# Trimming the zero padding of the expert block in an eight-element transformer kernel

### Which function is being tuned?

```python
probs = jax.nn.softmax(xf @ gate_w.T, axis=-1)
top_w, top_idx = jax.lax.top_k(probs, TOP_K)
top_w = top_w / jnp.sum(top_w, axis=-1, keepdims=True)
combine = jnp.zeros((T, N_EXPERTS), dtype=xf.dtype).at[rows, top_idx].set(top_w)
h1 = jnp.einsum('td,ehd->teh', xf, w1)
h3 = jnp.einsum('td,ehd->teh', xf, w3)
act = jax.nn.silu(h1) * h3
eout = jnp.einsum('teh,edh->ted', act, w2)
moe_out = jnp.einsum('ted,te->td', eout, combine)
shared = jax.nn.silu(xf @ sw1.T) * (xf @ sw3.T) @ sw2.T
return (moe_out + shared).reshape(bsz, seq_len, dim)
...
x = _layernorm(x + _L1_ffn_ref(x, ...), axis=-1)
```

### Which lines change?

The ninth chunk loses its 64 zero hidden units in the w1 and w3 weights, in the silu, in the multiplication and in the contraction with w2 (w2's own columns stay 128 wide, and its unused rows stay in the transfer). The `spread` product contracts over the 16 rows that hold combine weights in place of 128, of which 112 were zero. So the clearing of `comb_T` on GpSimd and its semaphore go. The expert weights' transfer shrinks from 4480 to 4352 float32 per partition, and the small tiles behind it in `dots` move by 128 columns.

```diff
--- before.py
+++ after.py
@@ -142,7 +142,7 @@
     C_AT, C_N = columns(weight_layout()[1])
     F1_AT, F1_N = columns(dict(w1=HID0, w2=HID0, h1=KC * HID0))
     F2_AT, F2_N = columns(dict(h2=KC * HID0, w3=KC * P))
-    M_AT, M_N = columns(dict(w1=(MC + 1) * P, w3=(MC + 1) * P, w2=(MC + 1) * P, spread=MC * P))
+    M_AT, M_N = columns(dict(w1=MC * P + HID1, w3=MC * P + HID1, w2=(MC + 1) * P, spread=MC * P))
 
     with ExitStack() as ctx:
         def sb(name, shape, dt=F32):
@@ -290,7 +290,7 @@
         silu1 = qT[:, 0:2 * S].rearrange("p (z s) -> p z s", z=2)
         gated = qT[:, 2 * S:4 * S].rearrange("p (z s) -> p z s", z=2)
         acts = vx[:, 0:(MC + 1) * S].rearrange("p (c s) -> p c s", c=MC + 1)
-        comb_T = qT[:, 4 * S:5 * S]
+        comb_T = qT[0:EXPERTS, 4 * S:5 * S]
         logit_m = sb("logit_m", [P, TT])
         def small(z, n):
             return dots[:, M_N + P * z:M_N + P * z + TT * n].rearrange("p (t e) -> p t e", t=TT)
@@ -405,7 +405,6 @@
         og_done = sem("og_done")
         ex_e_done = sem("ex_e_done")
         comb_done = sem("comb_done")
-        comb_zero = sem("comb_zero")
         y_out = sem("y_out")
 
         class Chain:
@@ -1398,7 +1397,6 @@
             @block.gpsimd
             def _(pool):
                 inverse_root(pool, 0)
-                nc.gpsimd.memset(comb_T, 0.0).then_inc(comb_zero, 1)
                 nc.gpsimd.memset(k_stack, 1.0)
                 start_gpsimd(Chain(pool, g_chain), pool)
                 inverse_root(pool, 1)
@@ -1422,12 +1420,13 @@
                 ins.then_inc(o_full, 1)
                 pe.wait_ge(o_free, O.nth("cT"))
                 for k in range(MC + 1):
-                    nc.tensor.matmul(a_bank(("m1", k))[:, :], mw("w1")[:, P * k:P * k + P], xT3[:, :], start=True,
+                    n = P if k < MC else HID1
+                    nc.tensor.matmul(a_bank(("m1", k))[0:n, :], mw("w1")[:, P * k:P * k + n], xT3[:, :], start=True,
                                      stop=True).then_inc(a_full, 1)
-                    nc.tensor.matmul(o_bank(("m3", k))[:, :], mw("w3")[:, P * k:P * k + P], xT3[:, :], start=True,
+                    nc.tensor.matmul(o_bank(("m3", k))[0:n, :], mw("w3")[:, P * k:P * k + n], xT3[:, :], start=True,
                                      stop=True).then_inc(o_full, 1)
                     if k < MC:
-                        nc.tensor.matmul(o_bank(("cb", k))[:, :], mw("spread")[:, P * k:P * k + P], comb_T, start=True,
+                        nc.tensor.matmul(o_bank(("cb", k))[:, :], mw("spread")[0:EXPERTS, P * k:P * k + P], comb_T, start=True,
                                          stop=True).then_inc(o_full, 1)
                 pe.wait_ge(o_free, O.nth(("m3", MC)))
                 pe.wait_ge(stack_in, 16 * 4 * SLOTS)
@@ -1436,7 +1435,8 @@
                     if t == TT - 1:
                         maxima(pe, O, o_bank, 0)
                     for k in range(MC + 1):
-                        ins = nc.tensor.matmul(bank[:, P * t:P * t + P], acts[:, k, P * t:P * t + P], mw("w2")[:, P * k:P * k + P],
+                        n = P if k < MC else HID1
+                        ins = nc.tensor.matmul(bank[:, P * t:P * t + P], acts[0:n, k, P * t:P * t + P], mw("w2")[0:n, P * k:P * k + P],
                                                start=k == 0, stop=k == MC)
                         for i, h in after_product(t, k):
                             rows_scores(o_bank, i, h)
@@ -1452,10 +1452,11 @@
                 act.wait_ge(o_free, O.nth("lg"))
                 nc.scalar.activation(gates_e[:, :, 0:EXPERTS], logits[:, :, :], ACT.Exp).then_inc(ex_e_done, 1)
                 for k in range(MC + 1):
+                    n = P if k < MC else HID1
                     bank = filled(("m1", k))
                     if k >= 2:
                         act.wait_ge(o_free, O.nth(("m3", k - 2)))
-                    nc.scalar.activation(silu1[:, k % 2], bank[:, :], ACT.Silu).then_inc(a_free, 1)
+                    nc.scalar.activation(silu1[0:n, k % 2], bank[0:n, :], ACT.Silu).then_inc(a_free, 1)
 
             @block.vector
             def _(dve):
@@ -1487,13 +1488,13 @@
                 nc.vector.tensor_tensor(comb[:, :, :], comb[:, :, :], rec_e[:, :].unsqueeze(2).to_broadcast([P, TT, EXPERTS]),
                                         ALU.mult).then_inc(comb_done, 1)
                 bank = filled("cT")
-                dve.wait_ge(comb_zero, 1)
-                nc.vector.tensor_copy(comb_T[0:EXPERTS], bank[0:EXPERTS, :]).then_inc(o_free, 1)
+                nc.vector.tensor_copy(comb_T, bank[0:EXPERTS, :]).then_inc(o_free, 1)
                 for k in range(MC + 1):
+                    n = P if k < MC else HID1
                     bank = filled(("m3", k))
                     dve.wait_ge(a_free, A.nth(("m1", k)))
-                    dst = gated[:, k % 2] if k < MC else acts[:, k]
-                    nc.vector.tensor_tensor(dst, bank[:, :], silu1[:, k % 2], ALU.mult).then_inc(o_free, 1)
+                    dst = gated[:, k % 2] if k < MC else acts[0:n, k]
+                    nc.vector.tensor_tensor(dst, bank[0:n, :], silu1[0:n, k % 2], ALU.mult).then_inc(o_free, 1)
                     if k < MC:
                         bank = filled(("cb", k))
                         dve.wait_ge(o_free, O.nth(("m3", k)))
@@ -1597,8 +1598,7 @@
     memv = a["L1_attn_mem_v"].transpose(1, 0, 2).reshape(MEM, H1 * HD1)
     ffn1 = [a["L0_ffn_w1_w"].T, a["L0_ffn_w2_w"].T, chunked(a["L0_ffn_h1_w"].T)]
     ffn2 = [chunked(a["L0_ffn_h2_w"].T), chunked(a["L0_ffn_w3_w"].T)]
-    up = [np.concatenate([a[f"L1_ffn_{n}"].reshape(MC * P, D), a[f"L1_ffn_s{n}"], np.zeros((HID1, D), np.float32)]).T
-          for n in ("w1", "w3")]
+    up = [np.concatenate([a[f"L1_ffn_{n}"].reshape(MC * P, D), a[f"L1_ffn_s{n}"]]).T for n in ("w1", "w3")]
     down = np.concatenate([a["L1_ffn_w2"].transpose(0, 2, 1).reshape(MC * P, D), a["L1_ffn_sw2"].T, np.zeros((HID1, D), np.float32)])
     return {
```

### Where does the old version spend its time?

The page is one execution under the profiler, slowest core; times in us unless marked ns, Lnnn a source line. Parts: engine busy times, 40 slices in busy tenths (PEclk is TensorE's granted clock), DMA queues, the critical chain, the costliest instruction groups (busy, mean ns, idle before and its releaser), DMA issues. The chain is left out here.

```text
span 5026.5 us, 64367 instructions
## 1 busy us (share of the span) xinstructions
PE 3700.9 (74%) x19294; PEld 2129.3 (42%) x19294; DVE 2706.0 (54%) x9842; ACT 2092.7 (42%) x5898; POOL 1385.6 (28%) x3927
## 2 busy tenths in 40 slices
PE   4877588775887768877688766886768767787776
PEld 1335433364334543345433454334543345433553
DVE  2167741677326763267633676336752377523785
ACT  0256412564125641256412663126631266222762
POOL 1034500355003540035401353013530145201452
PEclk6977769877697776977769777697777977778778
DMA  2011210112102121021200212002210022100221
GB/s 83 1 31 21 46 45 1 32 26 50 36 0 34 26 53 30 0 36 26 54 27 0 38 30 50 27 0 41 31 45 27 1 42 32 43 27 7 37 31 45
DMA packets 99762, 152.40 MB, mean 30 GB/s; under 512 B 19518, under 2 KB 86998, under 8 KB 96126
## 3 DMA queue, kind: packets, MB, share of 16 engines
q1 hardware_dynamic: 99326, 147.40, 14.3%
HBM read 65.42 MB, written 9.59 MB: 15 GB/s over the span
## 5 line engine op out<-in xcount | busy, mean ns | idle before, releaser
L669 PE MATMUL pm<-mixin,pre_b 128*128 128x258 f32 (+15 forms) x1088 | 480.0, 565 | 351.6 <-ACT xs L793 170.0
L508 POOL TENSOR_TENSOR rstd<-var,powers 128x4 f32<-128x4 f32 x32 | 32.5, 1016 | 1946.6 <-DVE var L518 1946.6
L682 PE MATMUL pt<-wsc,attn 128*128 128x128 f32 x2560 | 445.8, 334 | 87.9 <-POOL wsc L577 85.8
L617 PE MATMUL pa<-kT,qT 64*128 64x132 f32 (+3 forms) x1024 | 326.9, 533 | 238.5 <-ACT dots L775 127.8
L1062 DVE TENSOR_REDUCE dots<-po 128x1 f32<-128x384 f32 (+3 forms) x374 | 238.4, 642 | 457.6 <-PE po L1048 452.2
L682 PEld LDWEIGHTS pt<-wsc,attn 128*128 128x128 f32 x2560 | 392.1, 236 | 170.8 <-POOL wsc L577 126.6
L1274 ACT ACTIVATE vx<-pa 128x512 f32<-128x512 f32 (+3 forms) x512 | 205.6, 436 | 548.2 <-PE pa L1157 545.9
L802 ACT ACTIVATE ex<-xs,thr 128x420 f32<-128x420 f32 (+12 forms) x624 | 347.7, 560 | 198.4 <-POOL thr L594 147.0
L669 PEld LDWEIGHTS pm<-mixin,pre_b 128*128 128x128 f32 x1088 | 221.8, 250 | 490.4 <-issue 337.9
L860 DVE MAX8 top<-xs 128x8 f32<-128x420 f32 (+15 forms) x384 | 163.3, 434 | 399.6 <-ACT xs L793 399.6
L1165 PE MATMUL pt<-vx,dots 128*32 128x512 f32 (+3 forms) x1024 | 342.4, 484 | 0.0
(11 more groups left out here) (262 smaller groups left out, 8137.8 us busy)
## 6 DMA issues: line engine op xcount, KB each, us to landing
dots<-moe_dram SPq DMA_DIRECT2D x8, 2240.0 KB, 9.3
kT<-parts_dram SPq DMA_DIRECT2D x216, 64.0 KB
dots<-ffn_dram SPq DMA_DIRECT2D x8, 1536.0 KB, 6.9
at<-ffn_dram SPq DMA_DIRECT2D x8, 1280.0 KB, 10.3
mixin<-dots SPq DMA_DIRECT2D x32, 258.0 KB
mixin<-dots SPq DMA_DIRECT2D x32, 242.0 KB
mixin<-dots SPq DMA_DIRECT2D x32, 226.0 KB
parts_dram<-at SPq DMA_DIRECT2D x18, 384.0 KB, 4.7
```

Of the source, the lines that this page charges most:

```text
L617: nc.tensor.matmul(bank_of(("qk", t, 2 * c + odd, z))[:, 0:jn], qT_v[at:at + HD1, c, P * t:P * t + P], kT_v[at:at + HD1, c, j0:j0 + jn], s ...
L669: ins = nc.tensor.matmul(bank[:, 0:jn], pre_b[:, :], mixin[:, m % MIX_SLOTS, j0:j0 + jn], start=True, stop=not last)
L682: ins = nc.tensor.matmul(bank[:, P * k:P * k + P], attn[:, m % A_SLOTS, P * k:P * k + P], wsc[:, m % A_SLOTS], start=True, stop=True)
```

### What were the times without the change?

| what | value |
|---|---|
| time, median of 3 runs | 5038.62 us (5028.31 to 5050.53) |
| the profiled execution's own time | 5028.31 us |
| its span in the trace | 5026.5 us |
| PE busy | 3700.9 us, 74% |
| DVE busy | 2706.0 us, 54% |
| ACT busy | 2092.7 us, 42% |
| POOL busy | 1385.6 us, 28% |
| mean granted TensorE clock | 0.782 |

### Did it help?

The kernel now needs 0.58% more time.

The changed kernel took 5070.81 us (median, 5065.63 to 5072.09) against 5038.62 us before (5028.31 to 5050.53): a ratio of 1.0058, 95% interval 1.0040 to 1.0078. The medians, of five executions each, lie 32 us (0.64%) apart; the ratio is estimated from all of them. The profiled execution took 5064.44 us with a span of 5062.8 us at a mean granted clock of 0.780; before, 5026.5 us at 0.782.

A forecast was written before the change was run, and what follows sets the result against it. The prediction took the block as bound first by the norm on VectorE, then by TensorE's expert products and the w2 sum. 5038.6 - 4.2 - 0.4 gave about 5034 us, 8 times in 10 between 5018 and 5052.

The forecast's parts named there:

- The step that failed: Expert products on TensorE: contracting over 64 or 16 rows was counted as 0, since as many columns stream as before.
- The columns argument: TensorE products: they stream as many columns as before, so contracting over fewer rows was counted as 0.
- The clearing on GpSimd: Norm: without the first clearing of comb_T (0.524 us) it should end 0.52 us earlier in each of 8 passes, 4.2 us.
- The narrower ninth chunk: Ninth chunk's silu and multiplication on VectorE stay as long; narrower operands give almost nothing; halved w2 products would give 7 us.
- narrower weight loads: Expert products on TensorE: these loads overlap other products; with the smaller transfer, 0 to 1 us in all.
- The rival: TensorE drops to the lower clock some 10 us earlier, some 4 us a pass, about 5070 us; slower by over 0.5%: 0.04.

### Why was the prediction wrong?

The forecast was 5034 us, between 5018 and 5052, and no difference that counts; the kernel took 5070.81 us against 5038.62 us before, slower by 0.58% (0.40 to 0.78%).

**The main cause.** The spread product's contraction was cut from 128 rows to 16, between w1 and w3 products over 128 rows. At each step from 128 rows to 64 or fewer, and at each step back, TensorE no longer loaded the next weights under the running product: the first load came after 0.76 us of idle time, in place of 0.24 us, and started together with its product in place of 0.43 us ahead. A chunk (a w1, a w3 and a spread product) has two such steps and took 2.96 us in place of 2.57 us at the full clock. Over 8 chunks and 8 passes, one for each batch element, that is 64 x 0.39 = 25 us. The part of the block from the norm's variance to the first w2 product grew by 30.3 us in all eight passes (343.9 to 374.2). The other 5 us lie where the clock rises: in four passes the second chunk took 4.4 to 4.8 us, partly at the lower level, where none took more than 2.97 us before. At the lower level a pair of steps costs hardly more than at the upper (a chunk of 5.71 us in place of 5.28 us). With that one edit in the kernel before, the time was 5071.76 us and that part 374.0 us. With the rest of the change and a spread product over 128 rows it was 5037.55 us. On the same chip, with nothing changed but the rows of the spread product, it was 5070.11 us over 64 rows and 5039.96 us over 96.

The Trainium skill, "TensorEngine Tiling (Array Packing)", section "Tiling Modes", lists layouts with 128, 64 and 32 rows, and of as many columns, and says that changing the mode drains TensorE. The runs agree: 64 and 16 rows cost alike, and 96, which fits only the layout of 128, makes no load late.

**The step that failed.** The prediction counted 0 for contracting over 64 or 16 rows, because as many columns stream as before. That term was 30 us: 5070.11 us with the spread product over 64 rows against 5039.96 us over 96. The columns argument holds for a product by itself, and the load is hardly shorter either: its median was 184 ns over 16 rows and 190 ns over 128. It leaves out what stands next to the product. The trace of before had the sign of what was at stake: the weight loads started 0.43 us ahead of their products in a stretch where TensorE was busy 24.1 of 24.9 us, so little there could absorb a load that is no longer ahead.

The Trainium skill, "TensorE: Matmul & The Clock Gate", section "LDWEIGHTS (loading the stationary operand)", says that a load's time follows its columns and not its rows. The 184 and 190 ns agree; the lost overlap is a cost beside that time.

The trace of before also showed the step itself. The score products of that kernel contract over 48 rows and stand between products over 128; here are two neighbours in its first w2 sum, a load and its product each, and each load starts together with its product:

```profile
666.66 0.10 PEld L1046 LDWEIGHTS po<-kT 48*128 48x128 bf16 x1 [0.22 <-issue]
666.66 0.39 PE L1046 MATMUL po<-kT 48*128 48x256 bf16 x1
666.98 0.10 PEld L1048 LDWEIGHTS po<-cstb 128*128 128x128 bf16 x1 [0.22 <-issue]
666.99 0.29 PE L1048 MATMUL po<-cstb 128*128 128x128 bf16 x1
```

Counted over the whole trace of before, at weights of 128 columns and where the product ahead was running or had ended within 0.12 us, all 2143 loads at a step between 128 rows and 48, 51 or 64, in either direction, started within 0.02 us of their product. Of the loads over 128 rows behind 128 rows, 7519 of 7544 started further ahead of theirs.

**The clearing on GpSimd: right in the norm, in part lost behind it.** The prediction said that the norm's VectorE operations are held by the two clearings and would end 0.52 us earlier without the first. They did end earlier: the four took 4.08 us in place of 4.55 us in all passes, and the longest went from 3.974 to 3.509 us beside a clearing of 3.511 us. That is 0.47 x 8 = 3.8 us of the forecast 4.2. But the path from the norm's var to the first w1 product summed to 138.1 us after against 137.6 us before. In four of eight passes it took 16.0 us (16.5 before), in the other four 17.9 to 18.7 us (18.4 in three passes before), where the next element's rotary products and the transposes ran more at the lower clock. In the four passes with the gain, variance to first w2 product took 46.6 to 47.0 us; the seven passes alike in the two kernels that only narrowed the spread product took 47.3 to 47.5 us. So the gain passes on where the clock rises alike, and is lost in where it rises otherwise; no run removes the clearing alone.

The Trainium skill, "SBUF — State Buffer", section "Who interferes with whom", tells of a port pair that GpSimd shares with VectorE operations in a two-port mode, which `tensor_scalar` can enter, and that whoever comes first holds for a whole instruction. The 3.509 us beside the 3.511 us agree.

**The narrower ninth chunk: almost nothing, as forecast, but not all of its loads overlap.** Silu and multiplication were hardly shorter (0.59 us and 682 ns on 64 partitions against 0.60 us and 691 ns on 128), and the trimmed chunk with a spread product over 128 rows took 5037.55 us. The prediction had its narrower weight loads overlap other products. The first of w1, a load of 64 columns behind products of 128, did not: it started with its product, after 0.76 us of idle time, which costs some 0.14 us a pass. Its w2 products over 64 rows also step between row counts, yet that sum stayed at 36 to 37 us a pass. Score products over 48 rows stand among them already, with late loads of their own; that this is why nothing was added was not tested.

**The rival: right side, wrong mechanism.** The prediction named about 5070 us as the slow outcome, by an earlier fall of the granted clock. The number was met by coincidence, through the steps in row count. The w2 sums, where the clock falls, took as long as before in seven of eight passes. In four passes the clock rose later in the expert products, which is the 5 us named above. It has another share in the two profiled executions: the kernel before had its last w2 sum wholly at the upper level, 25.2 us, and the changed one 37.3 us at a granted 0.54. That is 12 of the 36 us between the two spans, and other parts gave 6 us back.

**What stays open.** The kernel before spread from 5001 to 5047 us on one chip with the granted clock at 0.776 to 0.787, while the kernels with the spread product over 16 and 64 rows stayed within 5064 and 5076 us at 0.777 to 0.781. Those with it over 96 rows and with the trimmed ninth chunk alone were 0.35% and 0.25% slower than before there, though their loads, but for one a pass in the latter, run ahead; in their profiled executions (spans of 5036.5 and 5036.8 us against 5026.5 us for the kernel before) no w2 sum ran wholly at the upper level, which the kernel before had once, for 12 us. Whether that is the whole of the difference in the medians, and why they would get it less often, wasn't settled.

### What carries over to other kernels?

A smaller contraction saved TensorE nothing here, and it cost: before rows of zeros are cut from one operand, look at the products around it. Where their loads overlap, keep them on one side of the step, which here lay between 64 and 96 rows; a cut from 128 to 64 output columns makes such a step too. The sign in a profile is a weight load that starts with its product and not ahead of it, with idle time put down to issue. An argument that an operation gets no longer by itself says nothing of its neighbours; where the engine is busy all the time, ask what each step between unlike operations breaks.

### What did the runs show of the hardware that was not expected?

Cutting a float32 product of 128 x 512 from 96 to 64 rows between products over 128 rows added about 0.2 us for each step at the full clock (0.39 us for the pair), for weight loads that take 0.19 us. Narrowing the output columns instead (w1 and w3 of the ninth chunk, 128 rows by 64 columns) shortened the loads to 0.14 us. It made the first of them late, at the step from 128 columns to 64, and left those behind it ahead.

The w2 sum with its score products, the same 140 matmul records, took 25.2 us at a granted clock of 1.00 and 36 to 37 us at 0.54 to 0.58; one such pass in eight moves this kernel by 12 us, nearly three times what the clearing was forecast to give.
